# The rows of one embedding table in two batch tiles: 256 plain transfers from SP in place of two gathers from Pool

### Which function is being tuned?

```python
e = jnp.stack([tbl_0[ids[:, 0]], ..., tbl_25[ids[:, 25]]], axis=1)      # 512 x 26 x 128
all_emb = jnp.concatenate([bottom_output[:, None, :], e], axis=1)       # 512 x 27 x 128
gram = jnp.einsum('bfd,bgd->bfg', all_emb, all_emb)
z = gram[:, _TRIU_I, _TRIU_J]                                           # 351 pairs
h = jnp.concatenate([z, r_bottom_output], axis=1)
h = jnp.maximum(h @ W_top1 + b_top1, 0.0)                               # 479 -> 512
h = jnp.maximum(h @ W_top2 + b_top2, 0.0)                               # 512 -> 256
y = h @ W_top3
```

### Which lines change?

In tiles 2 and 3 the last gathered feature (`ROW_F`, the second of the last group) is no longer gathered by Pool. SP fetches the 128 row numbers of each of the two tiles to one partition of SBUF, loads them into registers eight at a time, and starts a transfer of 512 bytes for each row, with its address from the register. TensorE waits for 128 such transfers beside the one gather that is left in the group. SP does this after its last weight load, tile 2 first.

```diff
+    BY_ROW = range(2, TILES)
+    ROW_F = NGF - 1
+    ROWS_AT_ONCE = 8
...
+        row_ids = sb("row_ids", [1, len(BY_ROW), TB], i32)
...
+        row_ids_in = sem("row_ids_in")
+        rows_in = [sem(f"rows_in{t}") for t in BY_ROW]
...
+            def gather_rows(n, t):
+
+                source = tables[GATHERED[ROW_F - 1]]
+                for a in range(0, TB, ROWS_AT_ONCE):
+                    _, picked = nc.values_load_multi_w_load_instructions(
+                        row_ids[0:1, n, a:a + ROWS_AT_ONCE], engines=[mybir.EngineType.SP],
+                        min_val=0, max_val=source.shape[0] - 1)
+                    for i, row in enumerate(picked):
+                        sp.dma_start(raw[a + i:a + i + 1, t, ROW_F - 1, :],
+                                     source[bass.ds(row, 1), :]).then_inc(rows_in[n], 16)
+
+            sp.dma_start(row_ids[0:1, :, :].rearrange("o t b -> o (t b)"),
+                         ids_t_dram[GATHERED[ROW_F - 1]:GATHERED[ROW_F - 1] + 1, BY_ROW[0] * TB:]).then_inc(row_ids_in, 16)
+            sp.wait_ge(row_ids_in, 16)
+            for n, t in enumerate(BY_ROW):
+                gather_rows(n, t)
             sp.wait_ge(y_ready, TILES)
...
             for k, (t, g) in enumerate(ALL):
                 for f in GROUPS[g]:
+                    if f == ROW_F and t in BY_ROW:
+                        continue
...
             def turn_group(k):
                 t, g = ALL[k]
-                pe.wait_ge(group_in[k], 16 * len(GROUPS[g]))
+                if ROW_F in GROUPS[g] and t in BY_ROW:
+                    pe.wait_ge(group_in[k], 16 * (len(GROUPS[g]) - 1))
+                    pe.wait_ge(rows_in[t - BY_ROW[0]], 16 * TB)
+                else:
+                    pe.wait_ge(group_in[k], 16 * len(GROUPS[g]))
```

### What did one profiled run look like?

The page is one execution under the profiler, slowest core; times in us unless marked ns, Lnnn a source line. Parts: engine busy times, 40 slices in busy tenths (PEclk is TensorE's granted clock), DMA queues, the critical chain, the costliest instruction groups (busy, mean ns, idle before and its releaser), DMA issues.

```text
span 120.4 us, 2030 instructions
## 1 busy us (share of the span) xinstructions
PE 111.9 (93%) x750; PEld 80.7 (67%) x750; DVE 73.0 (61%) x187; ACT 52.6 (44%) x122; POOL 71.9 (60%) x82
## 2 busy tenths in 40 slices
PE   5859999999999999999988999998999996998993
PEld 2224445454545545459987999797998795998790
DVE  6079999999797979402575365823467402357520
ACT  4040225261808052448467264457363495354121
POOL 5777777677777877777767777677777500000000
DMA  2699385847375997221212212121221200000000
GB/s 38 201 408 384 119 282 98 299 105 269 118 255 143 294 282 155 59 50 44 65 46 64 50 44 65 44 65 48 52 59 44 65 8 0 0 0 0 5 0 1
DMA packets 7428, 13.03 MB, mean 108 GB/s; under 512 B 3071, under 2 KB 3583, under 8 KB 7418
## 3 DMA queue, kind: packets, MB, share of 16 engines
q1 hardware_dynamic: 5114, 8.18, 21.6%
q0 software_dynamic: 2304, 4.72, 15.0%
HBM read 12.89 MB, written 0.00 MB: 107 GB/s over the span
## 4 chain that ended last, share of the span: by engine, by line
PE 80%; ACT 6%; DVE 5%; DMA 5%; issue 1%; SPq 1%
PE acc L413 36%; PE dots L444 24%; PE acc L477 8%; PE turn L436 5%; DMA table<-in_tbl 5%; DVE gram L370 4%; ACT feat_t L267 3%; PE dots L502 3%; PE turn L502 2%; PE dots L453 1%; PE dots L513 1%; ACT feat_t L260 1%; ACT gram L276 1%; DVE pairs L386 1%; PE turn L513 1%
## 5 line engine op out<-in xcount | busy, mean ns | idle before, releaser
L242 POOL DMA_INDIRECT raw<-in_tbl,ids_all x72 | 70.4, 978 | 22.6 <-issue 21.6
L370 DVE COPY_PREDICATED gram<-second,dots 27x104 f32<-27x104 int32 x64 | 17.9, 279 | 20.4 <-ACT gram L276 19.8
L444 PE MATMUL dots<-feat_t 128*123 128x108 f32 x256 | 28.8, 273 | 0.9 <-ACT feat_t L267 0.7
L444 PEld LDWEIGHTS dots<-feat_t 128*123 128x123 f32 x256 | 28.1, 187 | 1.7 <-ACT feat_t L267 1.1
L340 DVE TENSOR_SCALAR onehot<-ids_half,row_no 128x512 bf16<-128x512 f16 x64 | 20.0, 383 | 6.1 <-ACT ids_half L256 6.1
L276 ACT COPY gram<-dots 27x112 f32<-27x112 f32 x64 | 15.6, 243 | 16.0 <-PE dots L444 14.8
L260 ACT COPY feat_t<-acc 128x512 f32<-128x512 f32 x8 | 8.5, 1066 | 28.8 <-PE acc L413 28.8
L267 ACT COPY feat_t<-turn 128x512 f32<-128x512 f32 (+1 forms) x20 | 18.8, 982 | 4.4 <-PE turn L436 4.3
L413 PE MATMUL acc<-onehot,table 128*128 128x512 bf16 x64 | 16.6, 406 | 1.7 <-DMA table<-in_tbl 1.7
L413 PE MATMUL acc<-onehot,low 128*128 128x512 bf16 x64 | 15.1, 379 | 0.0
L413 PE MATMUL acc<-onehot,rest 128*128 128x512 bf16 x64 | 15.1, 379 | 0.0
(11 more groups left out here) (41 smaller groups left out, 62.8 us busy)
## 6 DMA issues: line engine op xcount, KB each, us to landing
table<-in_tbl SPq DMA_DIRECT2D x8, 512.0 KB, 4.3
ids_row<-in_ids_t SPq DMA_DIRECT2D x8, 256.0 KB, 4.6
raw<-in_tbl,ids_all POOLq DMA_INDIRECT x72, 2.6
w_pairs<-in_w_pairs SPq DMA_DIRECT2D x1, 756.0 KB
w<-in_W_top SPq DMA_DIRECT2D x1, 512.0 KB
bottom_t<-in_r_t SPq DMA_DIRECT2D x1, 256.0 KB, 8.6
w_bottom<-in_w_bottom SPq DMA_DIRECT2D x1, 256.0 KB
ids_all<-in_ids SPq DMA_DIRECT2D x1, 52.0 KB, 2.2
```

Of the source, the lines that this page charges most:

```text
L242: nc.gpsimd.indirect_dma_start(out=raw[:, t, f - 1, :], out_offset=None, in_=tables[i], in_offset=bass.IndirectOffsetOnAxis(ap=ids_all[:, ...
L370: last = nc.vector.copy_predicated(gram[own, u * UQ:(u + 1) * UQ, 0:HALF], second[own], dots[u % 2][own, :, s * NF + KC:(s + 1) * NF])
L444: last = nc.tensor.matmul(dots[u % 2][0:GP, i, 0:SG * NF], feat_t[:, t, q].rearrange("d s f -> d (s f)")[:, 0:GP], feat_t[:, t, q, :, 0:NF ...
```

### How fast was the old version?

| what | before |
|---|---|
| device time, median of 3 | 122.89 us (122.7 to 122.97) |
| the profiled execution | 122.18 us, its span 120.4 us |
| TensorE matmul busy | 111.9 us (93% of the span) |
| VectorE busy | 73.0 us (61%) |
| ScalarE busy | 52.6 us (44%) |
| Pool busy | 71.9 us (60%), of it 70.4 in the 72 gathers |
| chain that ended last | TensorE 80%, ScalarE 6%, VectorE 5%, DMA 5%, issue 1%, SP's queue 1% |
| granted TensorE clock over the span | 1.0 |

### What was expected?

It took SP's chain of 256 one-row transfers to bound the kernel: at 0.6 us a row issues end at 44.3 + 153.6 = 197.9; plus 2 landing, 19.4 to the span's end and 1.8 beyond it, 221 us, range 165 to 270.

### Faster or slower?

Run time went up by 121.5%.

| what | before | after |
|---|---|---|
| device time, median of 4 runs each | 122.93 us (122.7 to 123.69) | 272.65 us (272.16 to 273.0) |
| ratio after / before | | 2.2153, 95% interval 2.205 to 2.2256 |
| the profiled execution's span | 120.4 us | 271.2 us |
| TensorE matmul busy | 111.9 us (93%) | 115.6 us (43%) |
| granted TensorE clock over the span | 1.0 | 0.717 |

What follows compares the result with a forecast made beforehand.

Steps and rivals of the forecast that it cites:

- the two gathers taken from Pool lie off the path: Pool's gathers run ahead of TensorE, so removing two, 1.25 us of issue each, takes nothing from the end.
- no more than 0.28 us for tile 2 and 0.21 for both tiles: Cost per row on SP at which rows land before TensorE wants them and time stays 122.9 us.
- 1% and 3% to anything but a loss: Chances for the whole kernel: faster 1%, within 0.2% 3%; slower had 96%.
- SP's shortest issue of 0.28: SP's shortest transfer issue before the change, a small one 0.48 us, taken as the price without register work.
- a serial chain on SP: The change adds 256 transfers one after another on SP; at 0.6 us each the issues end at 197.9.
- the cost of a row: SP's issue plus register work for one row: 0.33 to 0.85 us, likeliest 0.6.
- The small terms: Rows start near 44.3; after the last issue 2 us of landing and 19.4 us to the span's end.
- may come back at a lower clock and add a few us: TensorE, after idling long for SP's rows, might run at a lower clock, costing a few us.
- The register load: On SP, about 200 ns by the skill; beside 0.33 for the issue, 0.53 us a row and 203 us.

### Why was the prediction wrong?

**The main cause.** The kernel went from 122.9 to 272.65 us because SP spends 0.785 us of its own instruction time on each of 256 rows, one after the other, and TensorE waits for the 128th row twice, for 67.3 and 79.5 us. Of the 0.785 us, 0.097 is the share in loading eight row numbers into registers (0.777 us for eight), 0.261 the check of the row number against the table, and 0.429 the address and the start of the transfer, gaps included (the pieces come from different runs and add up to 0.787). That it is SP's instructions and not the transfers is shown by runs: with fixed row numbers, all 256 transfers and no register work, the kernel took 149.2 us; without the check alone 206.3; with the loads and checks but an eighth of the transfers 175.6.

**Where it was right.** It said that the two gathers taken from Pool lie off the path and are worth nothing: with both left out and nothing in their place the kernel took 122.44 us, 1.0024 of before (0.999 to 1.0059). It said that a row must cost SP no more than 0.28 us for tile 2 and 0.21 for both tiles to be free, and gave 1% and 3% to anything but a loss. That held: at the 0.30 us a row of the transfers with fixed row numbers, without any register work, TensorE still waited 5.0 us for tile 2's rows and 16.4 for tile 3's. The price beside it, SP's shortest issue of 0.28, did not: a one-row transfer took 0.225 to issue, 0.271 with the gap behind it. With the start at 48.7 us and the landing of about 1 us that were measured, though, only 0.25 and 0.20 us a row were left. And it put the loss on a serial chain on SP, then one landing and the rest of the kernel behind the last row.

**The step that failed: the cost of a row.** The prediction took 0.6 us a row, from an issue of 0.28 to 0.48 and register work of "from nothing to about as much as an issue". The issue was 0.225 us, less than any it had read; the register work, with the gaps between its instructions, was 0.785 - 0.225 - 0.046 = 0.51 us, more than twice the issue. Over 256 rows the 0.185 us are 47 of the 51.9 us by which 221.1 fell short of the profiled execution's 273.0. Two things had been left out: the check, which the source names only by its arguments `min_val` and `max_val`, and the gap of on average some 46 ns after each of SP's instructions, which makes even the 18 ns one cost some 64.

**The range.** The prediction let a row cost 0.33 to 0.85 us and worked out 152 and 285 us for these, but gave a range of 165 to 270. Nor are 0.33 and 0.85 what its terms add up to: an issue of 0.28 to 0.48 with register work of nothing to as much again is 0.28 to 0.96. The measured 0.785 lies inside the bounds of the term, and 272.65 outside the range of the time: the range was narrower than the sum that it came from.

**The small terms.** The rows began at 48.7 us and not at 44.3 (+4.4 us): the transfer of the row numbers took 1.29 us to issue, was issued by 43.3, and SP waited 5.5 us for it, not the 2.2 that the ids took at the start of the kernel. In that stretch, 43.3 to 48.7, the DMA engines were 0.89 busy, with the tower's weights issued just ahead; that this is the reason was not tried. TensorE went on about 1 us after the last row's issue and not 2 (-1). From the last group to the end of the span it took 20.7 us and not 19.4 (+1.3). The prediction had expected this of the clock ("may come back at a lower clock and add a few us"). The windows of after (us, busy us of each engine, granted clock, DMA share, GB/s) agree, waits and work in turn:

```profile
82.00:150.00 68.00, 0.92 (x9) 0.73 (x7) 0.00 (x0) 1.89 (x4) 8.86 (x10) 0.54 0.04 11
150.00:171.00 21.00, 19.85 (x149) 18.65 (x149) 8.63 (x27) 9.70 (x26) 0.00 (x0) 0.88 0.01 3
171.00:250.00 79.00, 0.00 (x0) 0.00 (x0) 0.00 (x0) 0.00 (x0) 0.00 (x0) 0.51 0.00 1
250.00:271.00 21.00, 18.19 (x137) 16.58 (x137) 7.69 (x25) 6.74 (x24) 0.00 (x0) 0.90 0.00 1
```

While TensorE idles the granted clock is about half, near the lower of its two levels, and the stretch behind each wait averages 0.88 to 0.90. After the second wait the clock was 0.50 from 250 to 253 us, 0.82 from 253 to 256 and 1.00 from 256 on. The 64 matmuls of the pair products that start at 251.82 take 8.25 us on TensorE's timeline (7.18 before), which is most of the 1.3; the work behind them takes as long as before.

**The register load.** The prediction also gave, apart from its own sum, what a figure of the Trainium skill would make of it. The Trainium skill, "Runtime: NRT & Kernel Launch", section "Instruction fetch mechanics", puts a register load at about 200 ns. This trace doesn't agree: eight registers loaded by one instruction from SBUF took 0.777 us, 97 ns each. By that figure of the Trainium skill a row was estimated at 0.53 us and the time at 203; the load was not the part that was missing, as it cost half of that.

### What carries over to other kernels?

A queue that is idle for 77 us is not 77 us of free work for transfers whose addresses come from data: price a row as the whole list of instructions that the queue runs for it (load, check, address, start, and a gap behind each; here 0.785 us, of which the start itself was 0.225), times the rows, against the time at which the first reader wants the last of them. Pool's gather started 128 rows in 1.25 us; the row-by-row form took 100. And before anything is moved off an engine, see whether its last result is waited for: here Pool's last gather was issued at 94.36 us, gathers landed 2.6 us later, and TensorE turned the group only at 100.99, so there was nothing to win, and with the two gathers simply left out the kernel took 122.44 us, as long as before.

### What did the runs show of the hardware?

- Checking a value that was loaded into a register cost SP 0.261 us (147 and 18 ns and two gaps), about as much as starting the transfer that used it (0.225 and a gap, 0.271).
- Between two of SP's instructions some 46 ns passed on average, about the same with and without register work (0.047 behind each transfer with fixed row numbers).
- A one-row transfer took 0.225 us to issue with its address from registers and 0.252 with a constant one: the constant address was no cheaper for the issue itself. The constant ones also followed each other more closely, every 0.30 us; which of the two made the 27 ns was not tried.
- One transfer of eight rows of 512 bytes took 0.302 us to issue, one of a single row 0.252, both with constant addresses: for eight times the bytes the issue grew by a fifth, so it is the number of transfers that SP pays for here.
